# Layer 0 shares out a batch's result on ScalarE in eight copies; layers 0 and 2 turn the maximum behind the high weighing

### Which function is being tuned?

```python
x = x + _L0_xattn_ref(_layernorm(x, axis=-1), ctx_1024, ...)     # layer 0, cross
...
    q = (xn @ Wq).reshape(b, n, HEADS, DIM_HEAD).transpose(0, 2, 1, 3) * scale
    k, v = (kv[..., :DIM_HEAD], kv[..., DIM_HEAD:])
    sim = jnp.einsum('bhid,bjd->bhij', q, k)
    attn = jax.nn.softmax(sim, axis=-1)
    out = jnp.einsum('bhij,bjd->bhid', attn, v)
...
    attn = jnp.einsum('bhnd,bhmd->bhnm', q, k) * scale[0]        # layer 2, cross
    attn = jax.nn.softmax(attn, axis=-1)
    x = jnp.einsum('bhnm,bhmd->bhnd', attn, v)
```

### What does the change do?

In layer 0, VectorE's one multiplication per batch becomes eight ScalarE copies with a scale per row, one for each unit, four in unit 0 and four in unit 1 of the next batch, each ahead of that unit's `keep_raw`. The reciprocal stays on VectorE. The semaphore `mixed_out` now counts eight a batch. In layers 0 and 2, `place_top` moves from ahead of `weigh_high` to behind it; layers 1 and 3 are as before.

```diff
# shared_attention (layer 0), TensorE
+                        if ahead_3:
+                            scores(*after(b, u, 3), 0)
+                        weigh_high(b, u)
                         if ahead_2:
                             if u == 3 and b:
                                 pe.wait_ge(heads_out, b)
                             place_top(*after(b, u, 2))
-                        if ahead_3:
-                            scores(*after(b, u, 3), 0)
-                        weigh_high(b, u)
...
-                            pe.wait_ge(mixed_out, b)
+                            pe.wait_ge(mixed_out, UNITS * b)
# ScalarE
                     act.wait_ge(mixed_done, UNITS * b + u + 2)
-                    if u == 0 and b:
-                        act.wait_ge(mixed_out, b)
+                    if u < 2 and b:
+                        act.wait_ge(mixed_out, UNITS * (b - 1) + (u + 1) * UNITS // 2)
                     act.activation(raw[:, u, :, :], ...)
...
+                def share_out(n, u):
+
+                    if u == 0:
+                        act.wait_ge(share_done, n)
+                        if n >= 2:
+                            act.wait_ge(mixed_turned, n - 1)
+                    act.activation(mixed[:, :, u, :], raw[:, u, :, 0:dv], ACT.Copy,
+                                   scale=share[:, u:u + 1]).then_inc(mixed_out, 1)
...
+                        if u < 2 and b:
+                            for u2 in range(u * UNITS // 2, (u + 1) * UNITS // 2):
+                                share_out(b, u2)
                         keep_raw(b, u)
...
+                for u in range(UNITS):
+                    share_out(B, u)
# VectorE
                 def share_out(n):
                     dve.wait_ge(raw_done, UNITS * n + 1)
+                    if n >= 2:
+                        dve.wait_ge(mixed_out, UNITS * (n - 1))
                     dve.reciprocal(share[:, :], raw[:, :, 0, dv]).then_inc(share_done, 1)
-                    dve.wait_ge(share_done, n)
-                    dve.tensor_tensor(mixed[:, :, :, :].rearrange("p n u f -> p u n f"), raw[:, :, :, 0:dv],
-                                      share[:, :].unsqueeze(2).unsqueeze(3).broadcast_to([P, UNITS, 2, dv]),
-                                      ALU.mult).then_inc(mixed_out, 1)
# pair_attention, TensorE; paired is true in layer 2 alone
-                        if paired and ahead_2:
-                            if u == 3:
-                                pe.wait_ge(heads_out, b + 1)
-                            place_top(*after(b, u, q, 2)[:2])
                         if ahead_3:
                             scores(*after(b, u, q, 3), 0)
                             if paired:
                                 scores(*after(b, u, q, 3), 1)
                         weigh_high(b, u, q)
+                        if paired and ahead_2:
+                            if u == 3:
+                                pe.wait_ge(heads_out, b + 1)
+                            place_top(*after(b, u, q, 2)[:2])
```

More of the change, by code:

```diff
@@ L991, in _ @@
                             scores(*after(b, u, 3), 3)
-                pe.wait_ge(mixed_out, B)
+                pe.wait_ge(mixed_out, UNITS * B)
                 turn_result()
```

### What did one profiled run look like?

How to read it: one execution, slowest core, us unless ns; L and a number is a source line. 1 busy time by engine, 2 the same in 40 slices (tenths; PEclk the granted TensorE clock), 3 DMA queues, 4 the chain that set the end, 5 groups by cost and what they waited for, 6 DMA issues and landing times. The chain is left out here.

```text
span 5493.5 us, 110147 instructions
## 1 busy us (share of the span) xinstructions
PE 4670.9 (85%) x43448; PEld 3251.5 (59%) x43448; DVE 3178.7 (58%) x6656; ACT 2452.6 (45%) x5263; POOL 2328.3 (42%) x2354
## 2 busy tenths in 40 slices
PE   5787878795899997779978989759979999977898
PEld 3466666684566666646646666435545666667565
DVE  4667676345666664444456666556556666644444
ACT  1455545321566662144435566322225666521554
POOL 1466767300466661033316666323315666600332
PEclk9899999866999996689989999879989999966899
DMA  1433232001344330011033343111114333200110
GB/s 51 155 97 111 95 114 92 28 0 36 85 111 106 102 84 8 3 62 46 31 82 98 99 118 106 30 38 44 47 42 105 96 97 105 75 14 2 54 46 31
DMA packets 238295, 376.94 MB, mean 69 GB/s; under 512 B 87696, under 2 KB 154616, under 8 KB 237626
## 3 DMA queue, kind: packets, MB, share of 16 engines
q1 hardware_dynamic: 237888, 371.31, 23.6%
HBM read 208.73 MB, written 28.54 MB: 43 GB/s over the span
## 5 line engine op out<-in xcount | busy, mean ns | idle before, releaser
L1841 DVE TENSOR_REDUCE cross_top_parts<-cross_score_ps 128x1 f32<-128x512 f32 (+3 forms) x1536 | 845.4, 571 | 553.0 <-PE cross_score_ps L1565 550.6
L1541 POOL TENSOR_TENSOR cross_probs_low<-cross_probs 128x512 f16<-128x512 f32 (+1 forms) x768 | 656.7, 879 | 955.7 <-ACT cross_probs L1767 955.4
L1541 POOL TENSOR_TENSOR cross_probs_low<-x_norm_t 128x512 f16<-128x512 f32 (+1 forms) x768 | 658.2, 878 | 338.1 <-ACT x_norm_t L1767 337.6
L2203 PE MATMUL ffn_up_ps<-ffn_xnt_high,ffn_w_up_high 128*128 128x512 f16 x992 | 390.4, 394 | 149.5 <-POOL ffn_w_up_low L2160 83.6
L2306 DVE TENSOR_TENSOR ffn_hid_low<-ffn_hid_piece,ffn_hid_high 128x512 f16<-128x512 f32 (+1 forms) x384 | 385.0, 1009 | 198.8 <-ACT ffn_hid_piece L2258 99.3
L1580 PE MATMUL cross_weight_ps<-cross_q_parts,cross_k_rows 98*128 98x128 f16 (+3 forms) x4992 | 468.9, 225 | 34.6 <-issue 14.6
L1565 PE MATMUL cross_score_ps<-cross_k_rows,cross_q_parts 33*128 33x512 f16 (+3 forms) x1280 | 436.2, 347 | 24.9 <-DVE cross_top_parts L1841 16.4
L1580 PEld LDWEIGHTS cross_weight_ps<-cross_q_parts,cross_k_rows 98*128 98x128 f16 (+3 forms) x4992 | 343.6, 101 | 176.3 <-issue 107.1
L2221 PE MATMUL ffn_out_ps<-ffn_w_down_high,ffn_hid_high 128*128 128x256 f16 (+1 forms) x1536 | 419.8, 273 | 8.2 <-DVE ffn_hid_low L2306 8.2
L2221 PE MATMUL ffn_out_ps<-ffn_w_down_high,ffn_hid_low 128*128 128x256 f16 (+1 forms) x1536 | 418.5, 272 | 0.0
L2221 PE MATMUL ffn_out_ps<-ffn_w_down_low,ffn_hid_high 128*128 128x256 f16 (+1 forms) x1536 | 418.4, 272 | 0.0
(11 more groups left out here) (307 smaller groups left out, 10965.2 us busy)
## 6 DMA issues: line engine op xcount, KB each, us to landing
cross_k_rows<-cross_k_high SPq DMA_DIRECT2D x768, 100.1 KB, 2.2
cross_k_rows<-cross_k_low SPq DMA_DIRECT2D x384, 100.1 KB, 2.2
cross_ctx_high<-kept_ctx_high SPq DMA_DIRECT2D x45, 800.5 KB
cross_ctx_low<-kept_ctx_low SPq DMA_DIRECT2D x45, 800.5 KB
x_res<-in_ctx SPq DMA_DIRECT2D x48, 512.0 KB, 5.4
cross_ctx<-in_ctx_t SPq DMA_DIRECT2D x15, 1601.0 KB, 7.5
kept_ctx_high<-cross_ctx_high SPq DMA_DIRECT2D x16, 800.5 KB, 9.7
kept_ctx_low<-cross_ctx_low SPq DMA_DIRECT2D x16, 800.5 KB, 11.1
```

The lines of the kernel that those rows point to most:

```text
L1541: pool.tensor_tensor(probs_low[u % 2][0:m, t0:t0 + k, :], probs[u % 2][0:m, t0:t0 + k, :], upper_half(m, u % 2, t0, t0 + k), ALU.subtract) ...
L1841: dve.tensor_reduce(top_parts[:, u % 2, n:n + 1], score_ps[n % 2][:, 0:w], AX.X, ALU.max).then_inc(part_found, 1)
L2203: mm = pe.matmul(bank[0:w, :], wp[:, c, part * hidden + a:part * hidden + a + w], xp[:, c, h * BANK:(h + 1) * BANK], start=(c == 0 and j = ...
```

### How long did it take before?

| what | value |
|---|---|
| time, median of 3 executions | 5495.09 us (5494.82 to 5500.47) |
| the profiled execution | 5495.3 us |
| its span in the trace | 5493.5 us, granted TensorE clock 0.895 |
| TensorE busy | 4670.9 us, 85% |
| VectorE busy | 3178.7 us, 58% |
| ScalarE busy | 2452.6 us, 45% |
| GpSimd busy | 2328.3 us, 42% |

### What was predicted before the run?

TensorE was taken to bound layer 0's cross attention, except for a once-a-batch stall behind VectorE's multiplication. The terms 70 + 10 + 25 + 3 + 11 + 7 + 20 - 16 = 130 us gave 5365 us, between 5325 and 5415.

### Did it help?

New time over old: 0.9974, so close to no change.

The changed kernel takes 5484.61 us (median of 10; 5480.31 to 5491.0), the kernel before in the same comparison 5497.86 us. The ratio is 0.9974 with a 95% interval of 0.9965 to 0.9984: faster by 13 us, where 130 were forecast.

The account below looks back on a forecast made before the run.

Parts of the forecast that it names:

- 108 of 130 us: Layer 0: stall 70 us, waits right behind it 10, half-clock work 25, last batch's shorter division 3.
- the 5.4 us: Layer 0's cross attention, once a batch: VectorE spends 5.4 us on one multiplication, and TensorE stands still for 5.0 us.
- 25 us for work at half clock: Layer 0, behind the stall: some 1.7 us a batch for work at half clock, about 25 us to gain.
- to gain 18 us there: Layer 0, maximum turned behind the high weighing: hides 11.2 us of head waits, and 7 of 25.3 us for the maximum.
- its 20 us: Layer 2, maximum turned behind the high weighing: some 20 us gained from a wait of 47.5 us.
- 2.5 us a batch against 2.2: Layer 0, ScalarE: eight scaled copies estimated at 2.2 us a batch, in two lots of 1.1 us.
- the 16 us set against both: Layer 0: copies delaying the copy that frees the sums' bank, and GpSimd perhaps holding the low weighing; 16 us lost.
- the slower time by ScalarE's order: Copies over 1 us each make exponentials and maxima late, some 9 us a batch; about 5510 us; chance of slower 0.02.

Follow-up runs that it names:

- the turning alone: Kernel before with only the maximum turned behind the high weighing in layers 0 and 2, VectorE keeping its multiplication: 5480.04 us, ratio 0.9947.
- the sharing out alone: Kernel before with only ScalarE's eight copies in place of VectorE's multiplication, the maximum still turned ahead of the high weighing: 5469.53 us, ratio 0.9929.

### Why was the prediction wrong?

The prediction: VectorE spends 5.4 us of its own on a multiplication, the maxima queue behind it, TensorE stands still for 5 us a batch; take the multiplication away, and the stall and the clock it costs are gone, 108 of 130 us.

- **The step that failed is the cause of the 5.4 us.** They were read as the multiplication's work. Its work is about 1.2 us, its shortest duration. In the kernel before it took 5.57 us and ended 1.08 us behind the last instruction of GpSimd's run. With part of GpSimd's work left out, so that the run had 1.8 us left when it started and not 4.5, it took 2.85 us and ended 1.09 us behind the run. The rest was a wait for GpSimd, which has a backlog at the end of each batch and works without a gap. The change took away one instruction with two inputs in SBUF, and the next such instruction in the same unit the low part of the keys, took over the wait: 5.62 us once a batch in place of 5.57, ending 0.55 us behind GpSimd's run. TensorE's longest wait went only from 5.3 to 4.6 us a batch, and all its waits for VectorE's maxima and heads in layer 0 from 106.8 to 82.4 us, which goes with the 21 us by which layer 0 is shorter. That the wait was handed on is the main cause of the result, 13 us instead of 130.
- **How this is shown.** On the changed kernel, with GpSimd's subtraction for the context cut to 16 columns, that instruction took 0.745 us as a rule and 1.03 at most, and the time fell to 5389.5 us, ratio 0.979. With GpSimd's work whole and one of the two inputs read from PSUM, it took 0.74 us in the midst of GpSimd's run, ratio 0.986. The transfers at the batch's start were there in both. By the Trainium skill, page "SBUF — State Buffer", section "Who interferes with whom", a VectorE instruction with two SBUF inputs contends with a GpSimd instruction that reads SBUF, and the second to come is blocked until the first is done. The traces agree on which instructions meet; but here VectorE was kept out over several of GpSimd's, not one: six were underway or began in the 5.1 us between its start and the end of GpSimd's run.
- **The trace before had it.** The same multiplication had a shortest length of 1.226 us; 14 of its 16 took 5.57, and one 3.31. All have one shape and so the same work, so the longer ones hold something else. The view of waits doesn't list it, as it lies inside the recorded length.
- **The clock.** The prediction's 25 us for work at half clock hung on the stall and stayed with it: 0.66 in the busy stretch behind the wait. With GpSimd's work cut the batches ran at 0.98 instead of 0.91.
- **The turning in layer 0 was right in direction, and put too low.** Turning the maximum behind the high weighing was to gain 18 us there; alone it shortened layer 0 by 30 us.
- **The turning in layer 2 gave nothing of its 20 us.** TensorE's listed waits did shrink, from 41.6 us for the turned maximum to 16.3 for the scores, but the part took 748.3 us after 747.4, and 754.8 with the turning alone. Two things took the gain. With the turn ahead, its one wait covered both score multiplications of a unit, which then started together; with the turn behind, the second often starts some 0.48 us after the first, in 52 of 256 pairs where there were 6, and this makes 22 us more. All four kernels with the turn behind show 52 or 53 such pairs, the three with it ahead 5 or 6. And in a like unit TensorE took 2.79 us from the first weights to the third group, against 2.68 before: the turn holds its neighbour up by 0.15 us as it did before, and also starts 0.09 us later behind the weighing than the next work used to. Over 128 units 0.11 us would be 14 us, an estimate. The two make 36 us, against 34 by which TensorE now gets sooner from the first weights to its next work (71.1 us before, 36.9 after, over the part). This is read from the traces; no run separates the two.
- **The two halves don't add up.** Alone they gave ratios of 0.9947 and 0.9929, together 0.9974: layer 0 was 30 us shorter with the turning alone, 31 with the sharing out alone and 21 with both. With both, GpSimd's run holds the low part of the keys for two instructions more than with the sharing out alone (5.62 us against 3.51). What decides at which of GpSimd's instructions VectorE gets in is open.
- **The costs that were feared stayed small.** ScalarE's eight copies were a little dearer than estimated, 0.39 us each by the record and 1.27 us for four, 2.5 us a batch against 2.2, but TensorE's wait for the copy behind them is 4.4 us in layer 0. GpSimd, which might have held the low weighing, does not appear in TensorE's waits for it. By these waits the 16 us set against both were put too high, and the slower time by ScalarE's order did not come.

### What carries over to other kernels?

Before an instruction's length is taken as a gain, compare its shortest with its median, and look at what GpSimd does at its start and end: a VectorE instruction with two inputs in SBUF that is far over its shortest length and ends at a fixed distance behind GpSimd's run was waiting here. Taking it away handed the wait to the next such instruction; what helped was less work for GpSimd, or one input from PSUM. Two changes that each help can take from each other, so each is timed alone too. And a wait that is moved may no longer be listed: in layer 2 it went between two multiplications that used to start together.

### What did the runs show of the hardware that was not expected?

- VectorE was kept out over several of GpSimd's instructions on end, for 5.1 us in the changed kernel, and got in between two of them in the kernel with the sharing out alone; GpSimd then took 0.44 us longer over its next two.
- A VectorE instruction of the same shape took 0.74 us with one input in PSUM and 5.62 us with both in SBUF, beside the same run of GpSimd's.
- With the stall out of the way by the input from PSUM, a transfer of context rows came too late by 4.7 us a batch (56.8 us in 12 waits); with GpSimd's work cut it was 1.8 us (22.0 in 12).
